# Starting feed-forward tiles inside the last weighing step of an attention and expert kernel

**Profile.** One profiled execution on the slowest core, in us unless ns is written; L12 is line 12 of the kernel. 1 busy time (PEld: TensorE's weight loads), 2 busy tenths in 40 slices (PEclk: granted clock), 3 DMA queues, 4 the chain that ended last, 5 costly groups with the idle time before them and its releaser, 6 DMA issues. The chain is left out here.

```text
span 362.1 us, 9849 instructions
## 1 busy us (share of the span) xinstructions
PE 292.4 (81%) x3063; PEld 235.9 (65%) x3063; DVE 266.2 (74%) x836; ACT 207.4 (57%) x516; POOL 157.1 (43%) x182
## 2 busy tenths in 40 slices
PE   1164897998989989899899899885798869999980
PEld 0143686666667667676676667553688759999980
DVE  6568566477788888988988899675487676767660
ACT  0461434586876867758667566582366635766640
POOL 8459610010160273461643715454067753444442
PEclk9995768599999999999999999997599987999995
DMA  5969986356554556556554540101442334541000
GB/s 119 289 206 248 207 294 167 70 208 145 173 161 100 190 127 188 185 144 203 163 153 163 122 137 5 65 5 61 118 119 84 120 126 129 141 131 62 23 9 0
DMA packets 64716, 48.54 MB, mean 134 GB/s; under 512 B 8385, under 2 KB 59886, under 8 KB 64672
## 3 DMA queue, kind: packets, MB, share of 16 engines
q1 hardware_dynamic: 56496, 38.62, 38.3%
q0 software_dynamic: 2832, 6.50, 5.2%
q10 hardware_dynamic: 5344, 2.89, 2.8%
HBM read 27.45 MB, written 21.00 MB: 134 GB/s over the span
## 5 line engine op out<-in xcount | busy, mean ns | idle before, releaser
L1066 DVE TENSOR_REDUCE neg_max<-s_bank 128x4 f32<-128x512 f32 x128 | 86.8, 685 | 15.0 <-PE s_bank L1264 14.3
L638 ACT ACTIVATE e_ring<-st_bank 128x512 f32<-128x512 f32 x128 | 75.2, 598 | 30.6 <-PE st_bank L1254 24.5
L1264 PE MATMUL s_bank<-k_stack,q_stack 97*128 97x128 bf16 x512 | 51.4, 226 | 7.3 <-DMA k_stack<-mask_scr 5.1
L1254 PE MATMUL st_bank<-q_stack,k_stack 100*128 100x256 bf16 x256 | 49.9, 277 | 3.7 <-DMA q_stack<-m_scr 2.2
L1182 PE MATMUL pv_bank<-w_stage 128*128 128x128 f32 x312 | 45.5, 290 | 6.1 <-DVE w_stage L981 6.1
L1264 PEld LDWEIGHTS s_bank<-k_stack,q_stack 97*128 97x128 bf16 x512 | 40.5, 102 | 13.5 <-DMA k_stack<-mask_scr 5.2
L1182 PEld LDWEIGHTS pv_bank<-w_stage 128*128 128x128 f32 x312 | 39.3, 197 | 10.1 <-DVE w_stage L981 8.1
L1233 PE MATMUL pv_bank<-e_ring,v_blk 128*32 128x128 f32 x1024 | 41.7, 281 | 0.0
L988 DVE TENSOR_SCALAR w_stage<-s_bank,b1T 128x128 f32<-128x128 f32 x78 | 23.8, 346 | 23.4 <-issue 12.7
L478 POOL DMA_INDIRECT routed<-rows,place x32 | 31.6, 987 | 13.2 <-issue 7.8
L484 POOL TENSOR_TENSOR q_parts<-q_rest,q_parts 128x512 bf16<-128x512 f32 x8 | 9.3, 1158 | 64.0 <-ACT q_parts L649 64.0
(11 more groups left out here) (202 smaller groups left out, 615.6 us busy)
## 6 DMA issues: line engine op xcount, KB each, us to landing
q_stack<-q_scr SPq DMA_DIRECT2D x32, 192.0 KB
k_stack<-k_scr SPq DMA_DIRECT2D x16, 384.0 KB
q_stack<-routed SPq DMA_DIRECT2D x37, 130.0 KB, 2.1
q_scr<-q_parts SPq DMA_DIRECT2D x8, 384.0 KB, 3.5
k_scr<-k_parts SPq DMA_DIRECT2D x8, 384.0 KB, 2.3
ctx_in<-in_ctx_dram SPq DMA_DIRECT2D x8, 256.0 KB, 2.8
w_stage<-in_L_ffn_W_dram SPq DMA_DIRECT2D x8, 256.0 KB, 5.3
q_scr<-q_parts SPq DMA_DIRECT2D x8, 256.0 KB, 3.4
```

The lines of the kernel that those rows point to most:

```text
L638: act.activation(e_ring[:, pos % 4], st_bank[:, pos % 2], ACT.Exp).then_inc(s["exp_done"], 1)
L1066: dve.tensor_reduce(neg_max[:, (pos // 4) % 2, SG * (pos % 4):SG * (pos % 4 + 1)], s_bank[:, pos % 2], AX.X, ALU.max, negate=True).then_in ...
L1254: last = pe.matmul(st_bank[:, pos % 2, 2 * j:2 * j + 2, :], k_stack[r][0:MROWS, 2 * g + j, S * b:S * (b + 1)], q_stack[r][0:MROWS, 2 * g + ...
L1264: last = pe.matmul(s_bank[:, pos % 2, j, :], q_stack[(r + 1) % 2][0:KROWS, pr, j % 2, S * b:S * (b + 1)], k_stack[(r + 1) % 2][0:KROWS, pr ...
```

**Starting point.**

| | before |
|---|---|
| median of three runs | 366.64 us |
| profiled execution | 363.87 us |
| its span in the trace | 362.1 us |
| TensorE matmul busy | 292.4 us (81%) |
| VectorE busy | 266.2 us (74%) |
| ScalarE busy | 207.4 us (57%) |
| GpSimd busy | 157.1 us (43%) |
| DMA, mean over the span | 134 GB/s |

**Reference program.**

```python
# x, ctx: 32 x 128 x 128 f32; 16 heads of 8; 8 experts, hidden 512
x = x + cross_attention(layernorm(x), ctx, ctx, Wq, Wk, Wv, Wo, lens)   # softmax over masked keys
f = layernorm(x).reshape(4096, 128)
expert = argmax(f @ centroids.T, axis=1)             # one expert for each row
alpha  = sigmoid(sum(f * centroids[expert], -1))
h = layernorm(f) * gamma[expert] + beta[expert]
y = f + relu(h @ W1[expert].T + b1[expert]) @ W2[expert].T + b2[expert]
out = x + alpha * y + (1 - alpha) * f
```

**Change tried.** The tiles begin one step earlier, at position 4 of step 9, beside the exponentials and the weighing of the last chunk. The accumulators of those steps occupy most banks, so tiles 0 to 7 put both halves of their hidden values into the two `s_bank` sides, one tile at a time, and their turned rows and sums into `pj_bank`; later tiles use the pairs of banks as before (tile 8's turned rows are still in `pj_bank`). Two early tables, after five and after six chunks, name 8 and 9 tiles; the second subtracts what the first has given out. The last chunk's statistics, scores, ranks and scatter all fall into step 10, between tiles. The late table follows at the end of step 10 and in positions 0 to 3 of step 11, and the padding tiles are written after the first four late reads.

```diff
-    ROUTED_EARLY = 6
-    NEARLY = 16
+    ROUTED = (5, 6)
+    EARLY = (8, 9)
+    ROUTED_EARLY = ROUTED[-1]
+    NEARLY = sum(EARLY)
     NLATE = NTILE - NEARLY
 ...
-    STEPS = NCH + 4
-    FFN_FROM = NCH + 2
+    STEPS = NCH + 3
+    FFN_FROM = NCH + 1
     UP_AT = 4
-    TABLE_AT = 24
-    BEFORE_LAST_SCATTER = 7
+    CROWDED = 8
+    EARLY_AT = ({(NCH, 14): (0,), (NCH, 15): (1,), (NCH + 1, 0): (2,), (NCH + 1, 1): (3, 4), (NCH + 1, 2): (5,)},
+                {(NCH + 1, 10 + part): (part,) for part in range(6)})
+    LATE_AT = {(NCH + 2, 15): (0,), (NCH + 3, 0): (1, 2), (NCH + 3, 1): (3,), (NCH + 3, 2): (4, 5), (NCH + 3, 3): (6,)}
 ...
-        y_sum = [oT_raw[:, 0, D * i:D * (i + 1)] for i in range(2)]
+        y_sum = [k_rest[:, D * i:D * (i + 1)] for i in range(2)]
 ...
+        count_ps = misc[:, 256:256 + E]
+
+        def up_bank(i, side):
+
+            return s_bank[:, side] if i < CROWDED else (s_bank, st_bank)[side][:, i % 2]
+
+        def y_bank(i):
+            return pj_bank if i < CROWDED else pv_bank[:, i % 2]
+
+        def z_bank(i):
+            return pj_bank if i <= CROWDED else pv_bank[:, i % 2]
+
+        def z_turned(i, half):
+
+            j = i + 1 if half == 0 else i + 2
+            return j if j < NTILE and (j <= CROWDED) == (half == 0) else None
 ...
-            sp.wait_ge(s["scattered"], 16 * (CB * ROUTED_EARLY + 1))
-            sp.wait_ge(s["table_ready"], 1)
-            for i in range(NEARLY):
-                load_tile(i)
-            sp.wait_ge(s["pad_ready"], 1)
-            for e in range(E):
-                row = sp.value_load(pad_place[0:1, e:e + 1], min_val=0, max_val=E * ROOM - P)
-                sp.dma_start(routed[bass.ds(row, P), :], empty[:, :]).then_inc(s["padded"], 16)
+            sp.wait_ge(s["st_done"], SLOTS * (NCH - 1))
+            for n in range(2):
+                sp.wait_ge(s["scattered"], 16 * (CB * ROUTED[n] + 1))
+                sp.wait_ge(s["table_ready"], n + 1)
+                for i in range(EARLY[0] * n, EARLY[0] + EARLY[1] * n):
+                    load_tile(i)
             sp.wait_ge(s["scattered_late"], 16 * (B - CB * ROUTED_EARLY))
-            sp.wait_ge(s["table_ready"], 2)
+            sp.wait_ge(s["table_ready"], 3)
             for i in range(NEARLY, NTILE):
+                if i == NEARLY + 4:
+                    for e in range(E):
+                        row = sp.value_load(pad_place[0:1, e:e + 1], min_val=0, max_val=E * ROOM - P)
+                        sp.dma_start(routed[bass.ds(row, P), :], empty[:, :]).then_inc(s["padded"], 16)
                 if i == SURELY_FULL:
                     sp.wait_ge(s["padded"], 16 * E)
 ...
-            for i in range(BEFORE_LAST_SCATTER):
-                store(i)
-            step(NCH // 2 + 1, 1)
-            for i in range(BEFORE_LAST_SCATTER, NTILE):
-                store(i)
+            def ffn(k, pos):
+                i, half = ffn_tile(k, pos)
+                if half == 0 and 2 <= i:
+                    store(i - 2)
+
+            for k in range(FFN_FROM, FFN_FROM + 6):
+                for pos in range(POS):
+                    if (k, pos) in ((NCH + 1, 7), (NCH + 2, 6)):
+                        route_vars(k - 3)
+                    if (k, pos) in ((NCH + 1, 10), (NCH + 2, 8)):
+                        residual(k - 3, (k - 3) % 2)
+                        normalise_again(k - 3, (k - 3) % 2)
+                    if (k, pos) in ((NCH + 1, 11), (NCH + 2, 9)):
+                        scatter(k - 4, k % 2)
+                    if (k, pos) == (NCH + 2, 15):
+                        scatter(NCH - 1, (NCH - 1) % 2)
+                    ffn(k, pos)
+            store(NTILE - 1)
 ...
+            def tables(k, pos):
+                for n in range(2):
+                    for part in EARLY_AT[n].get((k, pos), ()):
+                        early_table(n, part)
+                for part in LATE_AT.get((k, pos), ()):
+                    late_table(part)
 ...
-                    placing_at = (6, 9, 12) if not known or k <= NCH else (6, 7, 8) if k < STEPS - 1 else (4, 5, 6)
+                    placing_at = (6, 9, 12) if not known or k <= NCH else (6, 7, 8)
                     if pick and pos in placing_at:
                         placing(k - 4, r, placing_at.index(pos))
-                    if tail and pos == 10:
+                    if known and k == NCH + 2 and pos >= 13:
+                        placing(NCH - 1, (NCH - 1) % 2, pos - 13)
+                    if tail and pos == (8 if known and k == NCH + 2 else 10):
                         normalise_rows(k - 3)
 ...
@@ tensor
             def turn_z(i):
                 pe.wait_ge(s[f"tile_in{i % NIN}"], 16 * (i // NIN + 1))
-                if i >= 4:
+                if 2 < i <= CROWDED:
+                    pe.wait_ge(s["ysum_ready"], i - 2)
+                if i >= CROWDED + 4:
                     pe.wait_ge(s["ysum_ready"], i - 3)
-                pe.transpose(pv_bank[:, i % 2, D:2 * D], tile_in[i % NIN][:, 0:D], ident[:, :]).then_inc(s["zt_done"], 1)
+                pe.transpose(z_bank(i)[:, D:2 * D], tile_in[i % NIN][:, 0:D], ident[:, :]).then_inc(s["zt_done"], 1)
 
             def up(i):
                 if i == 0:
-                    pe.wait_ge(s["zT_ready"], 2)
+                    pe.wait_ge(s["max_done"], CREDIT + SLOTS * NCH)
+                if i <= CROWDED:
+                    pe.wait_ge(s["zT_ready"], i + 1)
+                if 0 < i <= CROWDED:
+                    pe.wait_ge(s["hidT_ready0"], i)
+                    pe.wait_ge(s["hidT_ready1"], i)
                 pe.wait_ge(s["w1_here"], i + 1)
                 for side in range(2):
                     for c in SIDES[side]:
-                        last = pe.matmul((s_bank, st_bank)[side][:, i % 2, c, :], w1_now[i % 2][:, P * c:P * (c + 1)], zT[i % 4], start=True, stop=True)
+                        last = pe.matmul(up_bank(i, side)[:, c, :], w1_now[i % 2][:, P * c:P * (c + 1)], zT[i % 4], start=True, stop=True)
                     last.then_inc(s[f"up_done{side}"], 1)
 
             def down(i):
+                if i == CROWDED - 1:
+                    pe.wait_ge(s["ysum_ready"], i)
                 pe.wait_ge(s["w2_here"], i + 1)
                 pe.wait_ge(s["hidT_ready0"], i + 1)
                 if i + 2 < NTILE:
@@ -1179,7 +1249,7 @@
                     pe.wait_ge(s["hidT_ready1"], i + 1)
                     pe.wait_ge(s["ysum_ready"], i - 1)
                 for c in range(FC):
-                    last = pe.matmul(pv_bank[:, i % 2, 0:D], hidT[i % 2][:, P * c:P * (c + 1)], w2_now[i % 2][:, D * c:D * (c + 1)],
+                    last = pe.matmul(y_bank(i)[:, 0:D], hidT[i % 2][:, P * c:P * (c + 1)], w2_now[i % 2][:, D * c:D * (c + 1)],
                                      start=(c == 0), stop=(c == FC - 1))
                 last.then_inc(s["down_done"], 1)
 
@@ -1187,14 +1257,14 @@
                 i, half = ffn_tile(k, pos)
                 if (k, pos) == (FFN_FROM, UP_AT - 1):
                     turn_z(0)
-                    turn_z(1)
                 if half == 0 and i < NTILE:
                     up(i)
-                if half == 1:
-                    if i >= 1:
-                        down(i - 1)
-                    if i + 2 < NTILE:
-                        turn_z(i + 2)
+                if half == 1 and i >= 1:
+                    down(i - 1)
+                if i is not None and z_turned(i, half) is not None:
+                    if (k, pos) == (NCH + 1, FT):
+                        pe.wait_ge(s["fT_ready"], NCH - 1)
+                    turn_z(z_turned(i, half))
 ...
-                    if tail and pos == FT:
+                    if tail and pos == (9 if known and k == NCH + 2 else FT):
                         pe.wait_ge(s["feats_ready"], k - 2)
+                        if known and k > NCH:
+                            i = ffn_tile(k, pos)[0]
+                            pe.wait_ge(s["ysum_ready"], min(i - 1, CROWDED))
+                            pe.wait_ge(s["zT_ready"], min(i + 1, CROWDED + 1))
                         if vals:
                             pe.wait_ge(s["v_ready"], CB * k)
                         else:
                             pe.wait_ge(s["fT_ready"], k - 3)
-                        if known and k == ROUTED_EARLY + 3:
-                            pe.wait_ge(s["count_read"], 1)
                         for b in range(CB):
                             last = pe.transpose(pj_bank[:, S * b:S * (b + 1)], feats[:, b, :], ident[:, :])
 ...
+                    if known and (k, pos) == (NCH + 2, 13):
+                        ranks(NCH - 1)
+                    if known and (k, pos) == (NCH, 14):
+                        count_rows(ROUTED[0])
+                    if known and (k, pos) == (NCH + 1, 10):
+                        pe.wait_ge(s["x1_done"], 1 + CB * (NCH - 1) + 1)
+                        count_rows(ROUTED[1])
+                    if known and (k, pos) == (NCH + 2, 15):
```

(77 more changed lines are left out.)

38 lines of the change are left out of this document (22 added, 16 removed).

**After the run.** Slower: a run takes 2.5% more time than it did.

The changed kernel takes 376.2 us (median of four runs, 373.31 to 378.56), against 367.48 us for the kernel before beside it: a ratio of 1.0249, with a 95% interval from 1.0136 to 1.0361. It is slower; I had forecast 357.5 us. Medians here are of all runs of a kernel; ratios are of its runs in the faster of two states to such runs of the kernel before, measured beside it. The profiled execution took 373.31 us, with a span of 371.5 us (before: 362.1).

A forecast was written before the change was run, and what follows sets the result against it. TensorE was taken to set the pace from the settled tiles on. Losses of 9.4 and 4.5 us, together 13.9, less 5 us of new waits, left 9: 366.6 - 9 = 357.6, predicted 357.5 us, 8 times in 10 between 350 and 367.

The forecast's parts named there:

- The late tiles wait behind padding, and half of that loss comes back: From 290 to 300 us, TensorE loses 4.5 us while tiles wait behind padding; about half or more comes back.
- the sum: Whole kernel: 13.9 us lost by TensorE, less 5 us of new waits, leaves 9 us gained from 366.6 us.
- Nearly all of the 9.4 us behind the last exponentials come back: From 245 to 260 us TensorE stands or runs slowly, losing 9.4 us; nearly all was expected back.
- The first tile's read behind the first table costs about 1 us: At the first tile, its read right behind the first table is a new wait of about 1 us.
- Tiles moved into the weighing step lengthen it by about their own 2.0 us each: The weighing step is nearly full on TensorE, 4.55 of 5 us, so each tile adds about 2.0 us.
- The single banks were priced at 3 us for tiles 6 to 8: Tiles 6 to 8 run serially in single banks with no attention work between, about 1 us each.
- The last chunk's routing in one step was priced at 1 us: The last chunk's routing, packed into one step, is a new wait of about 1 us.
- The way to a slower end: Weighing-step tiles cost 4 us, not 2, and the late read stalls as before: 370 us; slower by over 1%: 0.13.

**Why the prediction was wrong.**

**The main cause.** The changed kernel is slower because the tiles that depend on the last chunk now wait for their reads longer than the early start gains. Counted from the start of the weighing step, it is 7.1 us ahead when tile 6 starts, and then loses 8.9 us between tiles 16 and 17 and 6.8 us between tiles 17 and 21, where TensorE stands 7.8 and 4.7 us for a read. With the late tiles reading rows that were there already, so that neither wait was left, tile 38 came as early as in the kernel before (117.7 and 117.5 us; 126.5 in the changed kernel): 8.8 of the 9.0 us lost, in traces that differ by up to 2 us at like places. The ratio to the kernel before fell from 1.0249 to 1.0082. With only the padding moved back ahead of the late reads, 5.6 us came back and the ratio was 1.0086.

**The late tiles wait behind padding, and half of that loss comes back.** This step failed, and it decided the sign. I had put 4.5 us of TensorE's loss before the late tiles down to the padding. In the trace of before, the padding was issued from 285.4 to 293.7 us, while the late table was ready only at 296.6: it filled a wait and made none. TensorE waited there 4.6 us, in six waits, for VectorE's copies of weights, which stood behind the late table's operations; the change moved these operations to later tiles and did not take them away. And the sum held no term for a wait of the late reads themselves, which had none in the kernel before. What the late read waits for is the last chunk's routing, and that begins with the end of the weighing, which the six tiles and the table ahead of them pushed from 18.2 to 34.2 us after the step's start. The routing in one step made up for most of that, by the traces (no run changed it alone): from the last exponential to the first late read it is 38.6 us for 50 before, so the read went out 4.5 us later, counted from the step's start, and not 16. But only 17 tiles can be named before the last chunk is routed, and the last of them started 7.5 us sooner, so TensorE stood 7.8 us. The padding behind four reads then did become a wait, of 4.7 us, and the clock fell with each of the two idle stretches (0.50 at 300 to 305, 0.86 over 320 to 330 us). The sum had a slip besides: it took the whole 4.5 us as won, where the text gave back half; with half it comes to 360 us.

**Nearly all of the 9.4 us behind the last exponentials come back.** Right for the most part: in the 15 us from 265 us, behind the last exponential of the changed kernel, TensorE does 12.0 us of work at full clock, where it did 5.6 from 245 to 260 us in the kernel before, so 6.4 us are back. At tile 6 the kernel is 7.1 us ahead, in spite of a new slow stretch from 230 to 240 us.

**The first tile's read behind the first table costs about 1 us.** A cost that I looked for at the wrong engine. The read cost 0.6 us; the table's own operations stood ahead of an addition that the attention needed, TensorE waited 2.3 us for it, and its clock fell from 1.00 to 0.50 for the next 5 us. With no tile in the weighing step, and the tiles in pairs of banks from tile 1 on, leaving the first table out shortened the step from 23.7 to 19.7 us and brought the kernel's end 3.8 us nearer to the step's start. The Trainium skill, in "TensorE: Matmul & The Clock Gate", Part 1, has an idle engine fall to 1.2 GHz and a busy one return to 2.4. The traces agree on a fall to half and a return: with no tile in the step and the first table in it, the clock was 0.60, 0.50 and 0.54 of full speed in the three stretches of 5 us from the wait of 2.3 us on, and full again in the next. So the 4.0 us by which the table lengthened the step are more than the wait itself.

**Tiles moved into the weighing step lengthen it by about their own 2.0 us each.** Near enough: it grew from 24.1 us with no tile in it to 34.2 with six, 1.7 us each. The single banks were priced at 3 us for tiles 6 to 8; from tile 6 to 8 the changed kernel took 6.5 us for 4.7 before, 1.8 us more. Where all eight such tiles lay behind the weighing step, giving them the pairs of banks back gained 6.3 us over the eight and 3.8 at the end. The last chunk's routing in one step was priced at 1 us; tiles 8 to 16, among which it falls, took 22.9 us for 25.2 before, but the 25.2 hold the waits behind the late table, so what the packing cost is not shown.

**The way to a slower end.** I had named tiles of 4 us each in the step and an unchanged late stall, at 370 us. The tiles did not cost that, and the stall was not unchanged: 376.2 us.

**My first account after the result fell too, in part.** I held that the six tiles in the weighing step, by delaying the last chunk, were all of the loss. With those tiles moved behind the step the late wait did go, but the kernel still took 372.28 us (1.0195 of before): the first table and the single banks were left, 3.8 us each at the end when counted from the step's start. And with no late wait at all I expected a span of 355 us and measured 364.0: the late table's operations on VectorE, which in the changed kernel lie mostly below the read's wait, then held TensorE 4.5 us in two waits. That the early start could win with all of these gone was not tried.

**What to carry to other kernels.**

Before work is moved ahead of a stage, follow what hangs on that stage's end: here 22 of 39 tiles hung on it, and the gain of the other 17 ended at the first late read. Look at whether a transfer that stands ahead of an awaited one only fills a wait; put behind the awaited one, it delays the next. And small operations put into an engine's ordered stream are priced by what stands behind them, with the slow clock that followed a wait of 2.3 us of TensorE here, not by their own time. Before a loss is put down to a transfer, look whether the idle engine waits for one: here the list of its waits named VectorE.

**What the runs showed of the hardware.**

In the run with no tile in the weighing step, TensorE's clock fell after a wait of 2.3 us, and it stayed at 0.50 of full speed from 240 to 245 us, in which the engine was busy 4.75 of the 5 us; from 250 us it was full again. Weighing matmuls of 16 records then took 1.08 us in place of 0.64. And the clock need not be the same in two executions of one stream of instructions: from 265 to 270 us it was 1.00 in the changed kernel, and 0.68 in the kernel whose late tiles read early rows, which differs from it only behind that place.

Eight padding tiles of 130 KB kept SyncE's queue for 8.75 us, and they started 1.2 us apart, though the DMA instruction itself took 0.33 us; the number of the row is loaded ahead of each. DMA stood at 0.47 and 0.45 of its time from 310 to 320 us, so the fifth late read waited behind these issues while more than half of the DMA time was free. The Trainium skill, in "DMA: Bandwidth & Descriptors", section "Issuing engines are not separate DMA queues", calls the time to initiate a DMA "usually small relative to the DMA itself". For the instruction alone the trace agrees, 0.33 us beside the 2.1 us of a read from issue to landing; eight of them with their loads made a wait of 4.7 us.
